# Adding the row constant where the scores leave PSUM, in a sparse graph attention kernel on 8 cores

## The chip, the cores and the metric

The kernel runs on 8 cores of one Trainium2 chip. Each core computes one graph of the batch, and no core talks to another. The metric is the device time of the slowest core, in microseconds.

## What is computed

```
h = relu(layernorm(x))                                  # 8 graphs x 1024 nodes x 64
q, k, v = h @ Wq + bq, h @ Wk + bk, h @ Wv + bv         # 8 heads of 64
s = einsum('bmhd,bnhd->bhmn', q, k) / sqrt(64) + edge_bias[edges]
s = leaky_relu(s, 0.2)
s = where(edges > 0, s, -1e9)
out = x + softmax(s) @ v (heads joined) @ Wp + bp
```

The edges are drawn with a density of 1/128, so a row has about 8 neighbours of 1024. All edges that exist have kind 1, so the edge bias is one number for each head.

## The kernel before, in words

The nodes are cut into 8 tiles of 128 queries. A tile has 8 groups of 16 queries; with 8 heads, a group fills 128 partitions (head x query). For each group the keys that any of its queries uses are gathered by matmuls with 0/1 selections (`onehot`, L1472) into 256 slots. Two groups form a pair, and there are 32 pairs, p = 0 to 31.

The scores of a pair are three matmuls for each of its two groups into a PSUM bank (`scores`, L1113 to L1116): mask, high and low part of the query. The part of the score that depends on the query row alone (query times key bias, plus the head's constants) is not in these matmuls. It is the row's constant `beta`, one number for each partition and group. It is computed in two halves, of 4 tiles each: a matmul (`fill_beta`, L1094), `pick_beta` (L1492) and `sum_beta` (L1498) on VectorE.

A score s that still lacks beta passes through these steps:

- take (`take_scores`, L1508, VectorE): out of PSUM into `w`, with the row maximum in `wmax`
- on every second step, for four columns (two pairs), three small VectorE operations: `shift_neg` (L1622), `shift` (L1638) and `a_bias` (L1641), which make of wmax and beta the leaky maximum and the two constants of the leaky line
- row operation (`line`, L897, GpSimd): `a_line` = 5 w + a_bias
- bend (`bend`, L1537, VectorE): `w` = max(w + shift, a_line), the leaky score less its maximum
- turned by TensorE (`turn_y`, L1139), exponential on ScalarE (`exp`, L1348), weighted sums (`weigh`, L1157), norm (`invert` L1523, `norm` L1530), turned back (L1164), projection (L1176)

The order on each engine is written out by hand: every engine has a function `step(s)`, run for s = -3 to 41, and each operation has a lag: the take of pair s, the row operation of pair s - 2, the bend of pair s - 3, the turn of s - 4, the weighted sums of s - 5, the norm of s - 6. Semaphores alone tie the engines together. Takes of pair p use one of two PSUM banks, so TensorE may write the scores of pair p once pair p - 2 is taken. VectorE's step is, in order: inverse, bend, norm, bend, the two takes, one selection piece of a later tile (`mark`, L1472), the first small operation, tile-wise counts and ranks (`count_used`, `take_ranks`), the neighbour sums of a block (`note_squares`, L1545), the second and third small operation, and one-off work.

GpSimd also splits the queries (`split_q`): q_hi (L918) and q_lo (L920, a subtraction of two SBUF tensors), and makes half-precision copies of keys (L905).

Of the kernel before, what the change touches and what calls it, by code (L numbers as in the profile page):

```python
# [8 lines left out]
ALU = mybir.AluOpType  # L9
ACT = mybir.ActivationFunctionType  # L10
AX_X = mybir.AxisListType.X
# [12 lines left out]
QSCALE = 1.0 / 8.0  # L24
UNIT = 2.0 ** -12
# [22 lines left out]
def preln_graph_attention(nc, x, x_by_tile, x_by_half, adj_both, weights, bias_rows, edge_bias, out):  # L48
# [14 lines left out]
    with ExitStack() as ctx, ExitStack() as fast:  # L63
# [3 lines left out]
        def sem(name):  # L67
# [75 lines left out]
        shift_neg = sb("shift_neg", [P, 2 * RING], F32, fast)  # L143
        shift = sb("shift", [P, 2 * RING], F32, fast)
        a_bias = sb("a_bias", [P, 2 * RING], F32, fast)
# [81 lines left out]
        (scores_ready, scores_taken, neg_ready, shift_ready, a_bias_ready, a_ready, y_ready, y_turned, probs_ready,  # L227
         nat_done, nat_copied, pv_done, den_inv_ready, o_normed, o_turned_done, o_copied, proj_done, x_res_in, x_added,
         vec_added, summed, out_done, flag_steps, flag_turned, kinds_known) = (sem(n) for n in (
            "scores_ready", "scores_taken", "neg_ready", "shift_ready", "a_bias_ready", "a_ready", "y_ready", "y_turned",  # L230
# [617 lines left out]
        def _(pool):  # L848
# [42 lines left out]
            def line(p, u):  # L891
# [3 lines left out]
                pool.wait_ge(a_bias_ready, p // 2 + 1)  # L895
                pool.nop(nofuse=True)
                nc.gpsimd.tensor_scalar(a_line[:, i % 4, :], w[:, i, :], 5.0, a_bias[:, i:i + 1], ALU.mult, ALU.add)\  # L897
# [381 lines left out]
        def _(act):  # L1279
# [157 lines left out]
        def _(dve):  # L1437
# [73 lines left out]
            def four(p):  # L1511

                at = slot(p, 0)
                cols = slice(at, at + 4)
                return cols, beta[:, p // PPT].rearrange("p u i -> p i u")[:, p % PPT:p % PPT + 2]

            def as_pairs(part, cols):
                return part[:, cols].rearrange("p (i u) -> p i u", u=2)
# [14 lines left out]
            def bend(p, u):  # L1533
# [3 lines left out]
                nc.vector.scalar_tensor_tensor(w[:, i, :], w[:, i, :], shift[:, i:i + 1], a_line[:, i % 4, :],  # L1537
                                               ALU.add, ALU.max).then_inc(y_ready, 1)
# [59 lines left out]
            def step(s):  # L1598
# [16 lines left out]
                pairs = p is not None and p % 2 == 1  # L1615
# [172 lines left out]
```

## Time and profile before

| what | value |
|---|---|
| three runs | 139.04, 140.40, 144.76 us; median 140.4 |
| profiled execution | 139.05 us |
| its span, slowest core | 137.2 us (cores: 135.6 to 137.2) |
| mean granted TensorE clock, cores 0 to 7 | 0.988 to 0.999 of full |
| busy: TensorE, VectorE, ScalarE, GpSimd | 121.9 (89%), 117.4 (86%), 94.9 (69%), 90.3 us (66%) |

The span is the time from the first to the last instruction on a core; the rest of the execution's time, 1.85 us, lies around it. Busy times are sums of the instructions' durations. On VectorE an instruction begins before the one ahead of it is through, so what an instruction costs its engine is the distance to the next start, and not its duration.

### The profile page before, as it was taken

To read this page: it belongs to the slowest core of one execution; us is meant where nothing else is said; L and a number is where in the kernel's file an instruction comes from. 1 tells how busy PE (TensorE), PEld (TensorE's weight loads), DVE (VectorE), ACT (ScalarE), POOL (GpSimd) and SP (SyncE) were. 2 spreads that over 40 slices of the span, in tenths; PEclk is the share of its full clock that TensorE was granted. 3 is DMA by queue.
4 is the path that set the end of the run, shared out by engine and by line. 5 is a ranking of instruction groups with operands and counts; after the bars stand their busy time and mean duration, and the time that the engine had idled before them with its cause. 6 is when DMAs were issued, how large, how long until landed. Compare 5 with 4: busy or idle time off the path is not lost.

```text
span 137.2 us, 4656 instructions; the slowest of 8 cores (135.6 to 137.2 us)
## 1 busy us (share of the span) xinstructions
PE 121.9 (89%) x1626; PEld 101.4 (74%) x1626; DVE 117.4 (86%) x477; ACT 94.9 (69%) x266; POOL 90.3 (66%) x159
## 2 busy tenths in 40 slices
PE   6979988999796959999997999989989999999960
PEld 2456765788595948897986878878978998988650
DVE  2688698989999999999989999999989799998610
ACT  3276689987855768789974597898918987536400
POOL 6951045898989678898898889888843626633000
PEclk9996899999999999999999999999999999999999
DMA  5799986258006200450027100000000000000001
GB/s 95 89 130 141 212 116 111 70 82 221 17 0 106 47 7 0 55 103 0 5 19 138 24 0 5 0 5 0 2 9 17 0 5 2 5 2 17 7 10 31
DMA packets 3232, 6.54 MB, mean 48 GB/s; under 512 B 1282, under 2 KB 1538, under 8 KB 3202
## 3 DMA queue, kind: packets, MB, share of 16 engines
q0 software_dynamic: 1296, 4.19, 20.7%
q1 hardware_dynamic: 1906, 1.97, 5.7%
q8 instruction: 15, 0.25, 0.8%
q14 instruction: 15, 0.12, 0.3%
HBM read 9.57 MB, written 0.79 MB: 75 GB/s over the span
## 4 chain that ended last, share of the span: by engine, by line
PE 43%; DVE 25%; POOL 14%; issue 10%; ACT 3%; DVEq 0%; POOLq 0%; ACTq 0%
PE bank L1157 8%; PE bank L1139 6%; DVE w L1508 5%; DVE onehot L1472 5%; PE bank L1164 4%; POOL a_line L897 4%; DVE w L1537 3%; PE bank L1115 3%; PE bank L1116 3%; PE bank L1113 3%; PE bank L1176 3%; PE bank L1050 3%; DVE shift_neg L1622 2%; PE bank L1064 2%; PE bank L967 2%
## 5 line engine op out<-in xcount | busy, mean ns | idle before, releaser
L897 POOL TENSOR_SCALAR a_line<-w,a_bias 128x256 f32<-128x256 f32 x64 | 35.8, 560 | 18.3 <-DVE a_bias L1641 13.1
L1537 DVE SCALAR_TENSOR_TENSOR w<-w,shift,a_line 128x256 f32<-128x256 f32 x64 | 34.7, 545 | 0.9 <-POOL a_line L897 0.9
L1508 DVE TENSOR_SCALAR_CACHE_REDUCE w<-bank 128x256 f32<-128x256 f32 x64 | 24.4, 416 | 2.2 <-PE bank L1116 2.0
L1311 ACT ACTIVATE t_sb<-bank 128x512 fp32r<-128x512 f32 x32 | 19.3, 612 | 7.6 <-PE bank L1129 6.2
L1157 PE MATMUL bank<-nat_sb,pt 128*64 128x65 f32 x512 | 22.0, 227 | 1.8 <-DVE o_norm L1530 1.8
L1115 PE MATMUL bank<-t_sb,q_hi 128*128 128x256 f32 x64 | 23.2, 365 | 0.0
L1348 ACT ACTIVATE pt<-bank 128x512 f32<-128x512 f32 x32 | 19.2, 599 | 4.2 <-PE bank L1139 4.1
L1157 PEld LDWEIGHTS bank<-nat_sb,pt 128*64 128x64 f32 x512 | 17.7, 137 | 4.1 <-issue 1.9
L920 POOL TENSOR_TENSOR q_lo<-q_full,q_hi 128x256 fp32r<-128x256 f32 x24 | 19.4, 807 | 2.0
L1139 PE MATMUL bank<-ident,w 128*128 128x128 f32 x128 | 19.6, 275 | 0.0
L1116 PE MATMUL bank<-t_sb,q_lo 128*128 128x256 f32 x64 | 17.9, 279 | 0.0
L1113 PE MATMUL bank<-mask_own,sel 128*128 128x256 bf16 x64 | 17.8, 277 | 0.0
L1472 DVE TENSOR_TENSOR onehot<-val,ranks_to 128x512 f16<-128x512 f16 x32 | 16.0, 510 | 0.0
L1371 ACT ACTIVATE o_turned<-bank 128x128 f32<-128x128 f32 x32 | 9.1, 285 | 8.7 <-PE bank L1164 8.6
L1139 PEld LDWEIGHTS bank<-ident,w 128*128 128x128 f32 x128 | 14.4, 140 | 0.7
L1363 ACT ACTIVATE adj_bf<-adj_bf 128x256 bf16<-128x256 bf16 x32 | 13.7, 428 | 0.0
L1341 ACT ACTIVATE q_full<-bank,q_bias_lo 128x256 f32<-128x256 f32 x24 | 10.1, 476 | 5.0 <-PE bank L1080 5.0
L1164 PE MATMUL bank<-ident,o_norm 128*128 128x128 f32 x32 | 10.0, 314 | 4.0 <-DVE out_sb L1566 1.5
L918 POOL TENSOR_SCALAR q_hi<-q_full 128x256 fp32r<-128x256 f32 x24 | 11.4, 474 | 2.7 <-ACT q_full L1341 1.9
L1050 PE MATMUL bank<-onehot,h_nl 128*128 128x256 f16 x64 | 12.3, 273 | 1.0 <-ACT t_sb L1311 0.6
L905 POOL TENSOR_SCALAR t<-t_sb 128x512 f16<-128x512 f32 x16 | 11.2, 701 | 2.7 <-ACT t_sb L1311 1.5
L1115 PEld LDWEIGHTS bank<-t_sb,q_hi 128*128 128x128 f32 x64 | 12.5, 195 | 0.3
(144 smaller groups left out, 268.1 us busy)
## 6 DMA issues: line engine op xcount, KB each, us to landing
adj_bf<-adj_both POOLq DMA_DIRECT2D x7, 512.0 KB, 7.5
adj_bf<-adj_both POOLq DMA_DIRECT2D x2, 256.0 KB, 8.5
stack_store<-h_stack SPq DMA_DIRECT2D x1, 512.0 KB, 6.8
wts<-weights SPq DMA_DIRECT2D x1, 386.0 KB, 5.5
wts<-weights SPq DMA_DIRECT2D x1, 260.0 KB, 4.6
x_rows<-x_by_tile SPq DMA_DIRECT2D x2, 128.0 KB, 2.8
x_res<-x_by_half SPq DMA_DIRECT2D x1, 256.0 KB, 4.6
out<-out_sb SPq DMA_DIRECT2D x8, 32.0 KB
```

Source lines behind the costliest of these rows:

```text
L897: nc.gpsimd.tensor_scalar(a_line[:, i % 4, :], w[:, i, :], 5.0, a_bias[:, i:i + 1], ALU.mult, ALU.add)\
L920: nc.gpsimd.tensor_tensor(lo, full, hi.bitcast(F32), ALU.subtract).then_inc(q_lo_ready, 1)
L1113: pe.matmul(dst, sel[:, g, :], mask_own[:, t % 2, 1 - g % 2], start=True, stop=False)
L1115: pe.matmul(dst, q_hi[:, y % 2, GPT * (t % 2) + g, :], keys, start=False, stop=False)
L1116: last = pe.matmul(dst, q_lo[:, y % 2, GPT * (t % 2) + g, :], keys, start=False, stop=True)
L1139: last = pe.transpose(turned_bank[:, P * (2 * u + k):P * (2 * u + k) + P], w[:, slot(p, u), P * k:P * k + P], ident[:, :])
L1157: last = pe.matmul(sums_bank(p)[rows, u, :], pt[:, p % 2, u, k, rows], nat_sb[:, p // PPT % 2, group(p, u), k, :], start=(k == 0), stop=(k ...
L1311: nc.scalar.activation(t_sb[:, t % 2].rearrange("p g t j -> p t g j")[:, 2 * f:2 * f + 2], keys_bank(t, f)[:, :].rearrange("p (t j g) -> p ...
L1348: nc.scalar.activation(pt[:, p % 2], turned_bank[:, :].rearrange("p (u k r) -> p u k r", u=2, k=2), ACT.Exp, scale=0.8).then_inc(probs_rea ...
L1472: nc.vector.tensor_tensor(onehot[:, t % 2, 2 * f:2 * f + 2], val[:, t % 2, 2 * f:2 * f + 2].unsqueeze(2).to_broadcast([P, 2, CAP, GPT]), r ...
L1508: nc.vector.tensor_scalar(w[:, i, :], row_banks[p % 2][:, SLOTS * u:SLOTS * u + SLOTS], 0.25, LEAST, ALU.mult, ALU.max, accum_out=wmax[:, ...
L1537: nc.vector.scalar_tensor_tensor(w[:, i, :], w[:, i, :], shift[:, i:i + 1], a_line[:, i % 4, :], ALU.add, ALU.max).then_inc(y_ready, 1)
```

## The change

The take now adds beta and no longer multiplies: `w` holds the full score (before: a quarter of the score without beta). Therefore the leaky maximum is one operation, `top` = max(0.2 wmax, wmax). The row operation becomes 0.2 w - top, the bend max(w - top, a_line), and the exponential loses its factor 0.8. Since the take needs beta, the sum over `same_h` and the first `pick_beta` and `sum_beta` move from the end of step 0 to the prologue and to the end of step -1. `top` stands where the first small operation stood, and GpSimd waits for it in place of the third.

```diff
 # take_scores
                 if u == 0:
                     if p >= RING:
                         dve.wait_ge(y_turned, p - RING + 1)
+                    if p % (PAIRS // 2) == 0:
+                        dve.wait_ge(beta_ready, p // (PAIRS // 2) + 1)
                     dve.wait_ge(scores_ready, p + 1)
-                nc.vector.tensor_scalar(w[:, i, :], row_banks[p % 2][:, SLOTS * u:SLOTS * u + SLOTS], 0.25, LEAST,
-                                        ALU.mult, ALU.max, accum_out=wmax[:, i:i + 1]).then_inc(scores_taken, 1)
+                nc.vector.tensor_scalar(w[:, i, :], row_banks[p % 2][:, SLOTS * u:SLOTS * u + SLOTS],
+                                        beta[:, t, u, p % PPT:p % PPT + 1], LEAST,
+                                        ALU.add, ALU.max, accum_out=wmax[:, i:i + 1]).then_inc(scores_taken, 1)
 # step on VectorE, after the selection piece
-                    if p % (PAIRS // 2) == 1:
-                        dve.wait_ge(beta_ready, p // (PAIRS // 2) + 1)
                     dve.wait_ge(scores_taken, 2 * p + 2)
-                    nc.vector.scalar_tensor_tensor(as_pairs(shift_neg, cols), as_pairs(wmax, cols), -5.0, beta_four,
-                                                   ALU.mult, ALU.subtract).then_inc(neg_ready, 1)
+                    nc.vector.scalar_tensor_tensor(top[:, cols], wmax[:, cols], LEAK, wmax[:, cols],
+                                                   ALU.mult, ALU.max).then_inc(top_ready, 1)
...
-                if pairs:
-                    dve.wait_ge(neg_ready, p // 2 + 1)
-                    nc.vector.scalar_tensor_tensor(shift[:, cols], wmax[:, cols], -1.0, shift_neg[:, cols],
-                                                   ALU.mult, ALU.min).then_inc(shift_ready, 1)
-                    dve.wait_ge(shift_ready, p // 2 + 1)
-                    nc.vector.tensor_tensor(as_pairs(a_bias, cols), as_pairs(shift, cols), beta_four, ALU.add)\
-                        .then_inc(a_bias_ready, 1)
...
-                if s == 0:
-                    dve.wait_ge(heads_begun, 3)
-                    nc.vector.tensor_reduce(head_rows[:, :], same_h[:, :], AX_X, ALU.add).then_inc(heads_ready, 1)
-                    dve.wait_ge(heads_ready, 1)
+                if s == -1:
                     pick_beta(0)
                     sum_beta(0)
 # line on GpSimd
-                pool.wait_ge(a_bias_ready, p // 2 + 1)
+                pool.wait_ge(top_ready, p // 2 + 1)
-                nc.gpsimd.tensor_scalar(a_line[:, i % 4, :], w[:, i, :], 5.0, a_bias[:, i:i + 1], ALU.mult, ALU.add)\
+                nc.gpsimd.tensor_scalar(a_line[:, i % 4, :], w[:, i, :], LEAK, top[:, i:i + 1], ALU.mult, ALU.subtract)\
 # bend
-                nc.vector.scalar_tensor_tensor(w[:, i, :], w[:, i, :], shift[:, i:i + 1], a_line[:, i % 4, :],
-                                               ALU.add, ALU.max).then_inc(y_ready, 1)
+                nc.vector.scalar_tensor_tensor(w[:, i, :], w[:, i, :], top[:, i:i + 1], a_line[:, i % 4, :],
+                                               ALU.subtract, ALU.max).then_inc(y_ready, 1)
 # exp on ScalarE
-                                     ACT.Exp, scale=0.8).then_inc(probs_ready, 1)
+                                     ACT.Exp).then_inc(probs_ready, 1)
```

The prologue now also holds `mark(1, 0)`, the sum over `same_h`, and `mark(1, 1)`, in this order.

VectorE at the start of the loop, before. The first two lines with `w,wmax` are the takes of pairs 0 and 1; `beta_pick` and `beta` are the constant's pick and sum:

```order
L1472 TENSOR_TENSOR onehot<-val,ranks_to 128x512
L1508 TENSOR_SCALAR w,wmax<-bank 128x256 x2
L1472 TENSOR_TENSOR onehot<-val,ranks_to 128x512
L1462 ISA val,val_max<-bank,used 128x64
L1462 ISA val_max 128x1
L1656 TENSOR_REDUCE head_rows<-same_h 128x1
L1492 SCALAR_TENSOR_TENSOR beta_pick<-bank,head_rows,same_q 128x512
L1498 TENSOR_REDUCE beta<-beta_pick 128x32
L1508 TENSOR_SCALAR w,wmax<-bank 128x256 x2
```


The same place with the change:

```order
L1471 TENSOR_TENSOR onehot<-val,ranks_to 128x512
L1491 SCALAR_TENSOR_TENSOR beta_pick<-bank,head_rows,same_q 128x512
L1497 TENSOR_REDUCE beta<-beta_pick 128x32
L1509 TENSOR_SCALAR w,wmax<-bank,beta 128x256 x2
L1471 TENSOR_TENSOR onehot<-val,ranks_to 128x512
L1461 ISA val,val_max<-bank,used 128x64
L1461 ISA val_max 128x1
L1509 TENSOR_SCALAR w,wmax<-bank,beta 128x256 x2
```


The pick and the sum now stand ahead of the first takes, and the sum over `same_h` has left this stretch.

VectorE around the end of step 7, where the neighbour sums lie between the small operations, before; `den_inv` begins step 8:

```order
L1508 TENSOR_SCALAR w,wmax<-bank 128x256 x2
L1472 TENSOR_TENSOR onehot<-val,ranks_to 128x512
L1622 SCALAR_TENSOR_TENSOR shift_neg<-wmax,beta 128x4
L1545 TENSOR_REDUCE neighbours<-square_sums 64x1 x4
L1638 SCALAR_TENSOR_TENSOR shift<-wmax,shift_neg 128x4
L1641 TENSOR_TENSOR a_bias<-shift,beta 128x4
L1523 RECIPROCAL den_inv<-bank 128x2
L1537 SCALAR_TENSOR_TENSOR w<-w,shift,a_line 128x256
```


The same place with the change:

```order
L1509 TENSOR_SCALAR w,wmax<-bank,beta 128x256 x2
L1471 TENSOR_TENSOR onehot<-val,ranks_to 128x512
L1612 SCALAR_TENSOR_TENSOR top<-wmax 128x4
L1538 TENSOR_REDUCE neighbours<-square_sums 64x1 x4
L1516 RECIPROCAL den_inv<-bank 128x2
L1530 SCALAR_TENSOR_TENSOR w<-w,top,a_line 128x256
```


Two of the three small operations are gone; what follows the neighbour sums is now the next step's inverse and bend.

## Rows read from the trace of the kernel before

**Rows 1.** The page, part 4: chain that ended last, by engine and line.

```profile
PE 43%; DVE 25%; POOL 14%; issue 10%; ACT 3%; DVEq 0%; POOLq 0%; ACTq 0%
PE bank L1157 8%; PE bank L1139 6%; DVE w L1508 5%; DVE onehot L1472 5%; PE bank L1164 4%; POOL a_line L897 4%; DVE w L1537 3%; PE bank L1115 3%; PE bank L1116 3%; PE bank L1113 3%; PE bank L1176 3%; PE bank L1050 3%; DVE shift_neg L1622 2%; PE bank L1064 2%; PE bank L967 2%
```

**Rows 2.** Busy time by stretch, 112 to 124 us: PE, PEld, DVE, ACT, POOL.

```profile
112.00:124.00 12.00, 11.93 (x166) 10.94 (x167) 11.58 (x59) 6.92 (x24) 6.68 (x12) 1.00 0.02 4
```

**Rows 3.** Groups by line, whole span: DVE row work: take, three small ones, bend.

```profile
L1508 DVE TENSOR_SCALAR_CACHE_REDUCE w<-bank 128x256 f32<-128x256 f32 x64 | 24.4, 416 | 2.2 <-PE bank L1116 2.0
L1622 DVE SCALAR_TENSOR_TENSOR shift_neg<-wmax,beta 128x4 f32<-128x4 f32 x16 | 5.9, 371 | 0.1
L1638 DVE SCALAR_TENSOR_TENSOR shift<-wmax,shift_neg 128x4 f32<-128x4 f32 x16 | 2.7, 168 | 0.5
L1641 DVE TENSOR_TENSOR a_bias<-shift,beta 128x4 f32<-128x4 f32 x16 | 4.7, 294 | 0.5
L1537 DVE SCALAR_TENSOR_TENSOR w<-w,shift,a_line 128x256 f32<-128x256 f32 x64 | 34.7, 545 | 0.9 <-POOL a_line L897 0.9
```

**Rows 4.** Waits: GpSimd's row operation for the third small one (us, times, longest).

```profile
POOL a_line L897 <- DVE a_bias L1641: 13.1, 11, 2.9
```

**Rows 5.** Chain in order of time: start, us, what; first, third, last place.

```profile
39.96 0.17 DVE shift L1638
40.32 0.14 DVE out_const L1651
...
87.68 0.17 DVE shift L1638
87.87 0.61 DVE a_bias L1641
...
100.72 0.17 DVE shift L1638
101.01 0.49 DVE out_sb L1566 x2
```

**Rows 6.** VectorE in order of time: one small operation, GpSimd busy, then idle.

```profile
46.70 0.69 DVE L1622 SCALAR_TENSOR_TENSOR shift_neg<-wmax,beta 128x4 f32<-128x4 f32 x1
...
111.72 0.16 DVE L1622 SCALAR_TENSOR_TENSOR shift_neg<-wmax,beta 128x4 f32<-128x4 f32 x1
```

**Rows 7.** GpSimd in order of time: the two-operand subtraction beside two small ones.

```profile
46.59 0.78 POOL L920 TENSOR_TENSOR q_lo<-q_full,q_hi 128x256 fp32r<-128x256 f32 x1
...
87.72 0.74 POOL L920 TENSOR_TENSOR q_lo<-q_full,q_hi 128x256 fp32r<-128x256 f32 x1
```

**Rows 8.** Groups by line: PSUM-sourced operations with and without a pointer operand.

```profile
L1482 DVE SCALAR_TENSOR_TENSOR q_lo<-bank,q_bias_lo,q_hi 128x256 fp32r<-128x256 f32 x8 | 3.4, 477 | 0.0
L1443 DVE SCALAR_TENSOR_TENSOR g_lo<-bank,g_hi 128x256 fp32r<-128x256 f32 x4 | 1.5, 411 | 0.0
```

**Rows 9.** VectorE in order of time: the same two lines, then bend and take.

```profile
11.00 0.76 DVE L1443 SCALAR_TENSOR_TENSOR g_lo<-bank,g_hi 128x256 fp32r<-128x256 f32 x2
...
18.38 0.87 DVE L1482 SCALAR_TENSOR_TENSOR q_lo<-bank,q_bias_lo,q_hi 128x256 fp32r<-128x256 f32 x2
...
52.28 0.49 DVE L1537 SCALAR_TENSOR_TENSOR w<-w,shift,a_line 128x256 f32<-128x256 f32 x1
52.70 0.41 DVE L1508 TENSOR_SCALAR_CACHE_REDUCE w<-bank 128x256 f32<-128x256 f32 x1
```

**Rows 10.** VectorE in order of time: the first score takes, beta, third pair.

```profile
22.44 0.42 DVE L1508 TENSOR_SCALAR_CACHE_REDUCE w<-bank 128x256 f32<-128x256 f32 x1 [0.51 <-PE bank L1116]
...
22.79 0.42 DVE L1508 TENSOR_SCALAR_CACHE_REDUCE w<-bank 128x256 f32<-128x256 f32 x1
...
24.67 0.69 DVE L1498 TENSOR_REDUCE beta<-beta_pick 128x32 f32<-128x512 f32 x1
...
27.81 0.42 DVE L1508 TENSOR_SCALAR_CACHE_REDUCE w<-bank 128x256 f32<-128x256 f32 x1 [0.56 <-PE bank L1116]
```

**Rows 11.** TensorE in order of time: the first mask gather inside the loop.

```profile
24.98 0.65 PE L1064 MATMUL bank<-onehot,adj_bf 128*32 128x64 f16 x32
```

More of the change, by code:

```diff
@@ L24 @@
 QSCALE = 1.0 / 8.0
+LEAK = 0.2
 UNIT = 2.0 ** -12
@@ L142, in preln_graph_attention @@
         wmax = sb("wmax", [P, 2 * RING], F32, fast)
-        shift_neg = sb("shift_neg", [P, 2 * RING], F32, fast)
-        shift = sb("shift", [P, 2 * RING], F32, fast)
-        a_bias = sb("a_bias", [P, 2 * RING], F32, fast)
+        top = sb("top", [P, 2 * RING], F32, fast)
         den_inv = sb("den_inv", [P, 2, 2], F32, fast)
@@ L1506, in take_scores @@
                         dve.wait_ge(y_turned, p - RING + 1)
+                    if p % (PAIRS // 2) == 0:
+                        dve.wait_ge(beta_ready, p // (PAIRS // 2) + 1)
                     dve.wait_ge(scores_ready, p + 1)
-                nc.vector.tensor_scalar(w[:, i, :], row_banks[p % 2][:, SLOTS * u:SLOTS * u + SLOTS], 0.25, LEAST,
-                                        ALU.mult, ALU.max, accum_out=wmax[:, i:i + 1]).then_inc(scores_taken, 1)
[L1511 to L1518, printed above, removed]
+                nc.vector.tensor_scalar(w[:, i, :], row_banks[p % 2][:, SLOTS * u:SLOTS * u + SLOTS],
+                                        beta[:, t, u, p % PPT:p % PPT + 1], LEAST,
+                                        ALU.add, ALU.max, accum_out=wmax[:, i:i + 1]).then_inc(scores_taken, 1)
             def invert(p):
@@ L1614, in step @@
                     mark(*due)
-                pairs = p is not None and p % 2 == 1
-                if pairs:
-                    cols, beta_four = four(p - 1)
-                    if p % (PAIRS // 2) == 1:
-                        dve.wait_ge(beta_ready, p // (PAIRS // 2) + 1)
+                if p is not None and p % 2 == 1:
+                    cols = slice(slot(p - 1, 0), slot(p - 1, 0) + 4)
                     dve.wait_ge(scores_taken, 2 * p + 2)
-                    nc.vector.scalar_tensor_tensor(as_pairs(shift_neg, cols), as_pairs(wmax, cols), -5.0, beta_four,
-                                                   ALU.mult, ALU.subtract).then_inc(neg_ready, 1)
+                    nc.vector.scalar_tensor_tensor(top[:, cols], wmax[:, cols], LEAK, wmax[:, cols],
+                                                   ALU.mult, ALU.max).then_inc(top_ready, 1)
                 t = tile(s, COUNT)
@@ L1635, in step @@
                     note_alone(n)
-                if pairs:
-                    dve.wait_ge(neg_ready, p // 2 + 1)
-                    nc.vector.scalar_tensor_tensor(shift[:, cols], wmax[:, cols], -1.0, shift_neg[:, cols],
-                                                   ALU.mult, ALU.min).then_inc(shift_ready, 1)
-                    dve.wait_ge(shift_ready, p // 2 + 1)
-                    nc.vector.tensor_tensor(as_pairs(a_bias, cols), as_pairs(shift, cols), beta_four, ALU.add)\
-                        .then_inc(a_bias_ready, 1)
                 n = block_of(s, PROJECT)
@@ L1739, in _ @@
             nc.vector.tensor_tensor(same_h[:, :], same_h[:, :], const_bank, ALU.mult).then_inc(heads_begun, 1)
-            for f in range(2):
-                mark(1, f)
+            mark(1, 0)
+            dve.wait_ge(heads_begun, 3)
+            nc.vector.tensor_reduce(head_rows[:, :], same_h[:, :], AX_X, ALU.add).then_inc(heads_ready, 1)
+            mark(1, 1)
+            dve.wait_ge(heads_ready, 1)
             for s in range(FIRST, LAST):
```

4 lines of the change are left out of this document (2 added, 2 removed).

## Prediction

> **What bounds the kernel now.** I read the chain that ended last first [rows 1]. TensorE holds 43% of the span, VectorE 25%, GpSimd 14%: no engine bounds the kernel alone. The reader should see two entries in it: "DVE w L1508", the score takes, has 5% of the span, and "DVE shift_neg L1622" has 2%. Read in order of time, the chain runs over VectorE in most of 28 to 54 us and in short pieces at 72 to 75, 86 to 91 and 98 to 101 us, over GpSimd at 54 to 71 us, and over TensorE nearly everywhere else after 75 us. From 101 us to the end it is TensorE's alone. In the late stretch [rows 2] the second look shows TensorE busy 11.93 of 12.00 us and VectorE 11.58: two engines in step, TensorE a little ahead as the bound. So VectorE time is worth its full price in perhaps a third of the span, and in the rest only what is left before another engine's limit.
>
> The third look is at the operations that the change touches [rows 3]: 64 takes of 416 ns, three small operations on 128x4 elements, 16 times each, of 371, 168 and 294 ns, and 64 bends of 545 ns. The fourth is who waits for the last of the three: GpSimd's row operation, 11 times, 13.1 us in all [rows 4]. That looks like a prize and is none: the bend, which needs GpSimd's result, waited only 0.9 us in all for it [rows 3]. GpSimd's idle time there ends at nothing that is late.
>
> **What the change removes.** Two of the three small operations go. What they really cost is not their durations but the time from the start of the second to the start of whatever follows the third, waits for their own results included. They stand complete on the chain in five places [rows 5]. In the first it is 40.32 - 39.96 = 0.36 us. In the last 101.01 - 100.72 = 0.29. In the third it is 0.80 (87.68 to the third one's end, 87.87 + 0.61 = 88.48), because the third one took 0.61 us in place of 0.16. The other two lie between the first and the last. Sum on the path: 4 x 0.33 + 0.80 = 2.1 us. The other eleven lie beside TensorE or GpSimd, which hide them.
>
> Why 0.61? The same operation's neighbour, the first small one, took 0.69 us at 46.70 and 0.16 us at 111.72 [rows 6]. In the first case GpSimd was in its two-operand subtraction, 46.59 to 47.37, and the small one ended at 47.39; in the third place of the chain the small one ended at 88.48 and GpSimd's subtraction at 87.72 + 0.74 = 88.46 [rows 7]. At 111.72 GpSimd had nothing to do. So these operations, with both inputs in SBUF, wait for GpSimd's current operation to end. The Trainium skill ("SBUF — State Buffer", Who interferes with whom) says the same: a VectorE instruction with two SBUF inputs and a GpSimd instruction that reads SBUF exclude one another for the whole instruction. By that rule the wait belongs to the pair of engines and not to the removed operation, and the next two-input operation, the bend, would take it over; that is a rival below.
>
> The operation that stays, now called top, has two SBUF inputs of the same size and the same place in the order, so I cost it at what the first one costs today, wait included. I take 0.45 of the 0.80 in the third place as a gain that may be handed on to the bend.
>
> **What the change adds.** Each take reads its constant from SBUF in place of an immediate. No row of this kernel has this very form, so I bound it. Two operations of one kind, 256 columns from PSUM, differ in that one has a pointer operand: 477 ns with it, 411 without [rows 8], so 0.066 us in duration. What counts is the distance between starts: a run of two takes 0.87 us with it and 0.76 without [rows 9], so 0.87 - 0.48 = 0.39 against 0.76 - 0.41 = 0.35, about 0.045 us more. The bend, again 256 columns with a pointer, stands 0.42 us before its successor [rows 9], against 0.35 for the take (22.79 - 22.44, [rows 10]): 0.075 us. Bounds: 0.045 and 0.075 us per take; nothing suggests a gain, as the operand is an extra read. I take 0.055, nearer to the row that also reads PSUM. On today's chain the takes hold 5% of 137.2 = 6.9 us, at 0.35 each about 20 of the 64. Cost on the path: 20 x 0.055 = 1.1 us (0.9 to 1.5).
>
> The remaining edits. GpSimd's row operation multiplies by 0.2 and subtracts, of the same form as before: nothing. The exponential without its factor: nothing. The row operation becomes ready some 0.3 to 1 us sooner, which shortens GpSimd's idle time and not the bend's.
>
> **The start.** The pick and the sum of beta move ahead of the first take. Beta now costs 0.69 us for the sum [rows 10] and as much for the pick, so some 1.4 us of work goes in front. VectorE waited 0.51 us there for the first scores, so the first take starts about 1.0 us later, at 23.5. Behind it in VectorE's queue are the last selection piece of the next tile, which ended at 23.64 and now ends near 24.75, and the second pair of takes, which comes out 0.1 to 0.2 us sooner, since beta no longer stands between. Who waits: the mask gather on TensorE, at 24.98 [rows 11], needs that selection piece, 0.2 us to spare. The third pair's takes were waiting for TensorE anyway, 0.56 us at 27.81 [rows 10]. I cost the start at nothing; if the cover of 0.2 us is gone (GpSimd holds the port once), it costs up to 0.5 us.
>
> **The sum.** The profiled execution took 139.05 us. Minus 2.1, plus 1.1, is -1.0; a little of it is lost to the next limit, since TensorE and GpSimd stand close behind: -0.9, so 138.15 on that execution's footing. That execution equals the lowest of the three shown runs (139.04), and their median is 140.4, on which footing it would be 139.5. I give 138.6, between the two and nearer to the first.
>
> **Rivals.**
> *The wait is handed on.* The bend, or TensorE, takes up all that is freed. For it: the rows on GpSimd's subtraction [rows 7], and TensorE as the bound from 101 us on. Against it: four of the five places on the chain have no such wait in the removed pair. Of 2.1 the third place's 0.45 goes, half of the rest goes to TensorE or GpSimd, and 1.1 is paid: 2.1 - 0.45 - 0.8 - 1.1 = -0.25, so it comes out 0.25 slower, 139.3 at the profiled footing, or no change. The rule of the Trainium skill's page "SBUF — State Buffer", told above, speaks for this rival.
>
> *VectorE turns out to bound nearly all of it.* Then all 16 pairs count: 16 x 0.36 = 5.8 saved, 64 x 0.055 = 3.5 paid, and of the third one's excess over 165 ns (294 - 165, 16 times, 2.1 us) most is saved too: a net 4.1, so 135.0. For it: VectorE at 11.58 of 12.00 us. Against it: TensorE's 11.93.
>
> *Slower: the constant's read is not overlapped.* Suppose a take with a pointer, followed by the read of its accumulator, lets nothing begin before it has ended: 0.416 + 0.066 = 0.48 between starts in place of 0.35, 0.135 more. On today's chain 20 x 0.135 = 2.7 against 2.1: +0.6. Over the whole load 64 x 0.135 = 8.6 against 5.8: +2.8. Between them, as VectorE would then bound more of the span: +1.7, so 140.8. It decides from 2.1 / 20 = 0.105 us per take on the path, or 0.36 / 4 = 0.09 by load. Against it: both rows with pointers stay under 0.08.
>
> **Chances.** Forecast 0.42, handed on 0.35, VectorE everywhere 0.10, slower 0.13. The range: the low end lies near the middle between forecast and 135.0, at 136.4, the high end takes in 140.8 and the upper footing, 141.2. Two per cent, 2.8 us, is about what a measurement of this kernel can tell from no change. Faster by more: the third case and the best of the forecast, 0.13. Slower by more: the worst part of the last case, 0.06. Within: 0.81.
>
> **What the profile after would show.** The takes at 0.46 to 0.49 us each in place of 0.416, starts of the two of a pair 0.39 to 0.42 us apart. One small operation x16, of about 0.37 us mean. VectorE's busy time lower by 7.4 (2.7 + 4.7) and higher by some 4 us, so near 114. The wait of GpSimd for it well below 13.1 us. If the wait is handed on, the bend's mean rises above 545 ns. The first take near 23.5 us, the mask gather within 0.3 us of 24.98. The prediction is wrong if the takes' starts come 0.10 us or more further apart, if the first score takes are later than 24 us, or if VectorE, with the same busy time as now, shows new idle time.

## The result and the profile after

The changed kernel takes 154.39 us (median of 4 runs, 154.21 to 155.47), the kernel before 141.13 on the same chip (4 runs, 139.04 to 144.76). The ratio is 1.107 with the interval 1.094 to 1.119: 10.7% slower. Here and below a ratio is taken over the executions in which no group of cores lagged at a lower clock, while the medians are of all executions, so a ratio is not the quotient of two medians. The forecast was 138.6 us, at most 141.2. Even the slower rival, 140.8, was far below what came. The profiled execution of the kernel after took 155.47 us, its slowest core's span is 153.8 us (the cores 151.0 to 153.8), against 139.05 and 137.2 before.

First the page of the kernel after: busy time and share of the span by engine, the slices, and the chain that ended last, by engine and by line.

```profile
PE 127.0 (83%) x1626; PEld 104.8 (68%) x1626; DVE 123.3 (80%) x445; ACT 96.1 (63%) x266; POOL 127.4 (83%) x159
...
POOL 7921059999999999999999999999999999999200
PEclk9999999999879999985799999999995999999999
...
POOL 52%; PE 16%; issue 12%; DMA 12%; DVE 5%; POOLq 1%; DVEq 0%; SPq 0%
POOL a_line L896 34%; POOL q_hi L917 7%; DMA wts<-weights 6%; DMA adj_bf<-adj_both 6%; POOL t L904 5%; PE bank L1156 4%; POOL q_lo L919 3%; PE bank L1138 3%; PE bank L1163 2%; DVE w L1509 2%; POOL adj_bf L849 2%; PE bank L1175 1%; POOL x_res L941 1%; PE bank L1114 1%; PE bank L1112 1%
```

GpSimd was busy for 66% of the span before and is now busy for 83%, in nearly every slice from 23 to 142 us. It holds 52% of the chain where it held 14% [rows 1], and one line alone, the row operation, holds 34%. The number of instructions on GpSimd is the same, so one of them became longer. The groups by line say which (count, then busy us and mean ns of one, then idle time ahead and who ended it).

```profile
L896 POOL TENSOR_SCALAR a_line<-w,top 128x256 f32<-128x256 f32 x64 | 76.3, 1200 | 0.7 <-DVE top L1612 0.5
L1530 DVE SCALAR_TENSOR_TENSOR w<-w,top,a_line 128x256 f32<-128x256 f32 x64 | 41.1, 643 | 12.4 <-POOL a_line L896 12.1
L1509 DVE TENSOR_SCALAR_CACHE_REDUCE w<-bank,beta 128x256 f32<-128x256 f32 x64 | 28.2, 475 | 2.0 <-PE bank L1115 2.0
...
L1612 DVE SCALAR_TENSOR_TENSOR top<-wmax 128x4 f32<-128x4 f32 x16 | 4.1, 253 | 0.1
```

The row operation on the same 128x256 elements takes 1200 ns in place of 560: 64 x 0.64 = 41 us more work on GpSimd. The bend, which waited 0.9 us in all for it [rows 3], now waits 12.1, and is longer itself, 643 ns in place of 545. The takes (475 ns for 416) and the one small operation (253 ns) are what was to be expected. GpSimd's own wait for the small operation fell from 13.1 us [rows 4] to 0.5, but this is no gain: it fell because GpSimd is never early any more.

The same stretches as before ([rows 2] has the last of them for the kernel before): span of the stretch, busy time of PE, PEld, DVE, ACT and POOL with counts, granted clock, DMA share, GB/s.

```profile
54.00:71.00 17.00, 12.26 (x181) 10.89 (x178) 13.25 (x40) 9.98 (x28) 16.61 (x20) 0.92 0.19 32
84.00:98.00 14.00, 11.64 (x177) 10.25 (x179) 12.06 (x44) 9.99 (x28) 13.75 (x17) 1.00 0.03 7
112.00:124.00 12.00, 9.82 (x135) 8.47 (x134) 9.88 (x38) 5.42 (x17) 11.70 (x13) 0.86 0.03 7
```

From 112 to 124 us TensorE was busy 11.93 of 12.00 us and VectorE 11.58 before. Now they are at 9.82 and 9.88, and GpSimd at 11.70. TensorE's granted clock in this stretch is 0.86 of full speed, which lies between the levels of 1.2 and 2.4 GHz, so part of the stretch, 116.0 to 119.4 us, ran at the lower one; before it was 1.00 [rows 2]. Ahead of it TensorE works in pieces with idle time between them: 12.26 of 17 us from 54 to 71, where the clock is 0.92 too, and 9.82 of 12 here. GpSimd and VectorE in order of time show the new beat, GpSimd first.

```profile
60.51 0.61 POOL L849 DMA_DIRECT2D adj_bf<-adj_both  x1
61.17 2.27 POOL L896 TENSOR_SCALAR a_line<-w,top 128x256 f32<-128x256 f32 x2
63.42 0.61 POOL L904 TENSOR_SCALAR t<-t_sb 128x512 f16<-128x512 f32 x1
...
65.45 1.44 POOL L941 TENSOR_TENSOR x_res<-x_res,out_const 128x512 f32<-128x512 f32 x1
```

```profile
62.36 0.70 DVE L1530 SCALAR_TENSOR_TENSOR w<-w,top,a_line 128x256 f32<-128x256 f32 x1 [0.90 <-POOL a_line L896]
...
65.69 1.22 DVE L1612 SCALAR_TENSOR_TENSOR top<-wmax 128x4 f32<-128x4 f32 x1
```

Two row operations take 2.27 us with no idle time before or behind them, and the bend stands idle for 0.90 us until the first has ended. The last row shows the known wait for GpSimd's operation [rows 6, 7] at its longest: 1.22 us for 128x4 elements, while the residual's addition on GpSimd ran to 66.89.

### The profile page after: what moved, and what is told of

Read it like the earlier page. It is cut to its first block, busy times and chain, and to the rows that moved or that the text cites. A ratio compares the mean times of both kernels' runs of the same rounds, so it can differ in the third digit from the quotient of the medians.

```text
span 153.8 us, 4622 instructions; the slowest of 8 cores (151.0 to 153.8 us)
## 1 busy us (share of the span) xinstructions
PE 127.0 (83%) x1626; PEld 104.8 (68%) x1626; DVE 123.3 (80%) x445; ACT 96.1 (63%) x266; POOL 127.4 (83%) x159
## 4 chain that ended last, share of the span: by engine, by line
POOL 52%; PE 16%; issue 12%; DMA 12%; DVE 5%; POOLq 1%; DVEq 0%; SPq 0%
POOL a_line L896 34%; POOL q_hi L917 7%; DMA wts<-weights 6%; DMA adj_bf<-adj_both 6%; POOL t L904 5%; PE bank L1156 4%; POOL q_lo L919 3%; PE bank L1138 3%; PE bank L1163 2%; DVE w L1509 2%; POOL adj_bf L849 2%; PE bank L1175 1%; POOL x_res L941 1%; PE bank L1114 1%; PE bank L1112 1%
## 5 line engine op out<-in xcount | busy, mean ns | idle before, releaser
L896 POOL TENSOR_SCALAR a_line<-w,top 128x256 f32<-128x256 f32 x64 | 76.3, 1200 | 0.7 <-DVE top L1612 0.5
L1530 DVE SCALAR_TENSOR_TENSOR w<-w,top,a_line 128x256 f32<-128x256 f32 x64 | 41.1, 643 | 12.4 <-POOL a_line L896 12.1
L1509 DVE TENSOR_SCALAR_CACHE_REDUCE w<-bank,beta 128x256 f32<-128x256 f32 x64 | 28.2, 475 | 2.0 <-PE bank L1115 2.0
L1114 PE MATMUL bank<-t_sb,q_hi 128*128 128x256 f32 x64 | 24.4, 383 | 0.0
L1138 PE MATMUL bank<-ident,w 128*128 128x128 f32 x128 | 20.9, 289 | 0.0
L919 POOL TENSOR_TENSOR q_lo<-q_full,q_hi 128x256 fp32r<-128x256 f32 x24 | 18.2, 760 | 2.0
L1471 DVE TENSOR_TENSOR onehot<-val,ranks_to 128x512 f16<-128x512 f16 x32 | 17.5, 556 | 0.0
L1138 PEld LDWEIGHTS bank<-ident,w 128*128 128x128 f32 x128 | 15.3, 147 | 0.8
L1115 PEld LDWEIGHTS bank<-t_sb,q_lo 128*128 128x128 f32 x64 | 13.1, 205 | 0.0
L1354 ACT ACTIVATE nat_sb<-bank 128x256 f32<-128x256 f32 x32 | 12.4, 388 | 0.1
```

The costliest lines, as they stand in the source:

```text
L896: nc.gpsimd.tensor_scalar(a_line[:, i % 4, :], w[:, i, :], LEAK, top[:, i:i + 1], ALU.mult, ALU.subtract)\
L919: nc.gpsimd.tensor_tensor(lo, full, hi.bitcast(F32), ALU.subtract).then_inc(q_lo_ready, 1)
L1114: pe.matmul(dst, q_hi[:, y % 2, GPT * (t % 2) + g, :], keys, start=False, stop=False)
L1115: last = pe.matmul(dst, q_lo[:, y % 2, GPT * (t % 2) + g, :], keys, start=False, stop=True)
L1138: last = pe.transpose(turned_bank[:, P * (2 * u + k):P * (2 * u + k) + P], w[:, slot(p, u), P * k:P * k + P], ident[:, :])
L1471: nc.vector.tensor_tensor(onehot[:, t % 2, 2 * f:2 * f + 2], val[:, t % 2, 2 * f:2 * f + 2].unsqueeze(2).to_broadcast([P, 2, CAP, GPT]), r ...
```

## The experiments

Theory A: GpSimd does the pair multiply, subtract slower than the pair multiply, add, whatever surrounds it. The other letters are the rivals, as the expectations name them. Each result stands beside a run of the kernel before on the same chip; "cores" is the median over all cores' spans in the compared runs, 136.2 us for the kernel before in every comparison.

### Only the subtraction, in the kernel before

```
-   ...(a_line[...], w[:, i, :], 5.0, a_bias[:, i:i + 1], ALU.mult, ALU.add)
+   ...(a_line[...], w[:, i, :], 5.0, a_bias[:, i:i + 1], ALU.mult, ALU.subtract)
-   nc.vector.tensor_tensor(as_pairs(a_bias, cols), as_pairs(shift, cols), beta_four, ALU.add)
+   nc.vector.scalar_tensor_tensor(as_pairs(a_bias, cols), as_pairs(shift, cols), -1.0, beta_four,
+                                  ALU.mult, ALU.subtract)
```

> The kernel before, with one pair of edits: the third small operation makes the constant with the opposite sign, and GpSimd's row operation subtracts it (multiply, subtract) where it added it (multiply, add). Order, data, queue and number of operations are those of before. In the changed kernel that row operation took 1200 ns on average where it took 560. Theory A, the pair of operations multiply-subtract is itself slow on GpSimd: the row operation takes about 1140 ns here too, and the kernel lands at 150 to 156 us. Theory B, the shared read path (a different phase of the two engines) or theory C, the other numbers in w, made it slow: the row operation stays at 530 to 560 ns and the time within 1% of before.

Measured: 174.45 us (172.62 to 177.89) against 139.23, ratio 1.24. The page's groups of this kernel:

```profile
L897 POOL TENSOR_SCALAR a_line<-w,a_bias 128x256 f32<-128x256 f32 x64 | 81.3, 1270 | 7.1 <-DVE a_bias L1641 1.1
L1537 DVE SCALAR_TENSOR_TENSOR w<-w,shift,a_line 128x256 f32<-128x256 f32 x64 | 33.2, 520 | 28.6 <-POOL a_line L897 28.4
```

With takes, start and number as before, and the small operations too but for the form of the third (240 ns mean for 294), the row operation takes 1270 ns. Theory A holds, and the change's other parts are not needed for it. That this kernel is 20 us slower than the changed one was new, and is taken up below.

### The change with the addition in place of the subtraction

```
-   ...(a_line[...], w[:, i, :], LEAK, top[:, i:i + 1], ALU.mult, ALU.subtract)
+   ...(a_line[...], w[:, i, :], -LEAK, top[:, i:i + 1], ALU.mult, ALU.add)
-   (bend)  ALU.subtract, ALU.max)
+   (bend)  ALU.subtract, ALU.min, reverse0=True)
-   (exponential)  ACT.Exp)
+   (exponential)  ACT.Exp, scale=-1.0)
```

The scores' negative is carried, and the exponential turns the sign back: the kernel computes the same.

> The changed kernel, with GpSimd's row operation turned back to multiply-add: it forms -0.2 w + top, the bend forms min(top - w, that) with its first subtraction reversed, and the exponential takes scale -1. The result is the same, one small operation stays, takes read their constant, and the start is the changed one. Theory A: the row operation falls back to 530 to 560 ns and the time to 138 to 140 us; what is left against before is the rest of the change, which my sum put at -0.9 us. Theory B (phase on the shared path): the phases are those of the changed kernel, so the time stays above 150 us. Theory C (the numbers in w): they are the changed kernel's, so it stays above 150 us too.

Measured: 136.84 us (136.03 to 137.19) against 139.23, ratio 0.9845 (0.9758 to 0.9931), and once more as its own repetition, below. Page, groups and stretch of this kernel, and the same stretch of the kernel before:

```profile
PE 121.5 (90%) x1626; PEld 101.6 (75%) x1626; DVE 115.5 (85%) x445; ACT 94.9 (70%) x266; POOL 90.0 (67%) x159
...
L896 POOL TENSOR_SCALAR a_line<-w,top 128x256 f32<-128x256 f32 x64 | 36.1, 574 | 16.3 <-DVE top L1612 14.6
L1530 DVE SCALAR_TENSOR_TENSOR w<-w,top,a_line 128x256 f32<-128x256 f32 x64 | 36.0, 567 | 0.1
```

```profile
84.00:98.00 14.00, 14.00 (x202) 12.72 (x199) 13.39 (x53) 12.90 (x40) 12.46 (x20) 1.00 0.01 3
```

```profile
84.00:98.00 14.00, 13.19 (x192) 11.55 (x189) 13.56 (x52) 12.16 (x37) 12.29 (x21) 1.00 0.01 2
```

The kind of one operation, with the signs that go with it in the bend and the exponential, is all that separates 154.4 from 136.8 us. The row operation is at 574 ns, the bend waits for nothing, and TensorE is busy without a hole where it had 13.19 of 14.00 us before. This version beats both kernels; it is called the fast kernel below.

### Which pairs are slow

At the end of GpSimd's queue, when all else there is done, twenty operations on 128x256 elements, two of each kind.

```
+   nc.gpsimd.tensor_scalar(a_line[:, 0, :], w[:, 0, :], 5.0, a_bias[:, 0:1], ALU.mult, ALU.add)
+   nc.gpsimd.tensor_scalar(a_line[:, 2, :], w[:, 0, :], 5.0, a_bias[:, 0:1], ALU.mult, ALU.subtract)
...
```

> The kernel before, with 20 more operations at the end of GpSimd's queue, when VectorE has little left to do: ten forms of the same 128x256 operation, each twice, in the order multiply 5-add, multiply 5-subtract, multiply 0.2-add, multiply 0.2-subtract, add-multiply, subtract-multiply (constant first), multiply-subtract with both numbers in the instruction, multiply-max, add-subtract, add-add. They write into a buffer that nobody reads any more. Theory A in its narrow form: only multiply-add is fast, about 0.5 us, all others about 1.1. In a wider form: every pair with a subtraction is slow and the others are fast. Theories B and C: all take about 0.5 us. The value 5 or 0.2 should make no difference in any of them.

GpSimd of this kernel in order of time. The rows are, in this order, the first or second of: 5.0 multiply, add (L951); 5.0 multiply, subtract (L955); 0.2 multiply, add (L959); 0.2 multiply, subtract (L963); add, multiply (L967); subtract, multiply (L971); multiply, subtract with two immediates (L975); multiply, maximum (L979); add, subtract (L983); add, add (L987).

```profile
127.49 0.48 POOL L951 TENSOR_SCALAR a_line<-w,a_bias 128x256 f32<-128x256 f32 x1 [1.74 <-DVE w L1578]
...
128.64 1.15 POOL L955 TENSOR_SCALAR a_line<-w,a_bias 128x256 f32<-128x256 f32 x1
...
131.13 0.48 POOL L959 TENSOR_SCALAR a_line<-w,a_bias 128x256 f32<-128x256 f32 x1
...
132.28 1.15 POOL L963 TENSOR_SCALAR a_line<-w,a_bias 128x256 f32<-128x256 f32 x1
...
134.77 0.47 POOL L967 TENSOR_SCALAR a_line<-w,a_bias 128x256 f32<-128x256 f32 x1
...
135.91 1.15 POOL L971 TENSOR_SCALAR a_line<-w,a_bias 128x256 f32<-128x256 f32 x1
...
138.39 1.09 POOL L975 TENSOR_SCALAR a_line<-w 128x256 f32<-128x256 f32 x1
...
140.75 1.14 POOL L979 TENSOR_SCALAR a_line<-w,a_bias 128x256 f32<-128x256 f32 x1
...
143.24 1.16 POOL L983 TENSOR_SCALAR a_line<-w,a_bias 128x256 f32<-128x256 f32 x1
...
145.73 1.15 POOL L987 TENSOR_SCALAR a_line<-w,a_bias 128x256 f32<-128x256 f32 x1
```

Of the seven pairs only the two of multiply and add take 0.48 us. The other five take 1.07 to 1.16, with both numbers in the instruction too, and add with add among them. So it is the multiply-add that is fast, more than the subtraction that is slow.

### The parts of the change that the prediction priced

The pointer in the takes alone: a one-column tile that holds 0.25 takes the place of the number.

```
-   nc.vector.tensor_scalar(w[:, i, :], row_banks[...], 0.25, LEAST,
+   nc.vector.tensor_scalar(w[:, i, :], row_banks[...], quarter[:, 0:1], LEAST,
```

> The kernel before, in which each of the 64 takes reads its factor 0.25 from a one-column tile in SBUF and no longer from the instruction. It prices the pointer operand alone. In the profile of the changed kernel a take lasts 475 ns and two takes start 0.41 us apart, against 416 ns and 0.35. If the pointer is the cause: 470 to 480 ns here, and 0.5 to 2 us more in all (0.06 us times 20 takes on the chain to 0.06 times some 35). If VectorE is hidden where TensorE bounds: under 1 us. If the added constant itself (add in place of multiply) costs: 416 ns stays.

Measured: 141.12 us, ratio 1.0151 (1.006 to 1.0242); cores 137.6 against 136.2, so 1.4 us slower. The group in this kernel:

```profile
L1509 DVE TENSOR_SCALAR_CACHE_REDUCE w<-bank,quarter 128x256 f32<-128x256 f32 x64 | 28.2, 475 | 2.5 <-PE bank L1117 1.7
```

The two small operations alone: without the second and third, the row operation and the bend read `shift_neg`. So the minimum with the negative row maximum, and the constant in the row operation's offset, are left out.

```
-   pool.wait_ge(a_bias_ready, p // 2 + 1)
+   pool.wait_ge(neg_ready, p // 2 + 1)
-   (second and third small operation)
```

> The kernel before, with the second and the third small operation left out and nothing else changed: GpSimd's row operation and the bend read the first one's result in their place, so the leaky maximum is not computed and the output is not the reference's. It prices the two operations that the change removes, without pointer takes and without the moved start. Prediction's own term: 2.1 us off the path, so 1.5% faster. If VectorE bounds nearly everywhere: 4 to 6 us, 3 to 4%. If the wait is handed on to the bend: under 1 us, and the bend's mean rises well above 545 ns. From the cores of the second experiment (about 133 against 136 us, with the pointer's 1.3 us paid) I now expect 4 us.

Measured: 137.57 us, ratio 0.9879 (0.9806 to 0.9953); cores 134.5 against 136.2, 1.7 us faster. In time, this kernel's core 1 was 2.4 us ahead of the same core of the kernel before at the take of pair 9, and 1.1 us behind it at the take of pair 13. The place, GpSimd first and then VectorE, each in order of time:

```profile
57.82 1.26 POOL L942 TENSOR_TENSOR x_res<-x_res,out_const 128x512 f32<-128x512 f32 x1
59.18 1.35 POOL L897 TENSOR_SCALAR a_line<-w,shift_neg 128x256 f32<-128x256 f32 x2
```

```profile
59.69 0.49 DVE L1537 SCALAR_TENSOR_TENSOR w<-w,shift_neg,a_line 128x256 f32<-128x256 f32 x1 [1.74 <-POOL a_line L897]
```

VectorE came early and stood idle for 1.74 us, until GpSimd had added the residual and done its row operation. TensorE had nothing to do meanwhile, and then worked at the lower level of its clock. Two stretches of the same core (PE first, granted clock behind POOL):

```profile
58.50:60.50 2.00, 0.01 (x1) 0.01 (x1) 0.69 (x2) 1.36 (x3) 1.80 (x3) 1.00 0.20 39
60.90:64.30 3.40, 3.27 (x23) 2.62 (x19) 2.89 (x12) 1.71 (x6) 3.04 (x5) 0.50 0.00 0
```

Seven of the eight cores of this profile show both, some 2 us without a matmul between 58 and 62 us and 3.4 us at 0.50 of full clock that begin at 60.7 to 62.9 us. Neither the kernel before nor the fast kernel has a stretch at the lower clock between 53 and 130 us, on any core of its profiles. At half speed 3.4 us hold 1.7 us of TensorE's work less (an estimate), as much as the whole gain measured here. So part of what VectorE gained was lost to GpSimd, and part to TensorE's clock; no run divides the two.

The start alone: the pick and the sum of beta ahead of the first take, as in the change.

> The kernel before, in which the sum over same_h and the first pick and sum of beta stand where the change puts them: ahead of the first take. It prices the moved start alone. Prediction's own term: nothing, at most 0.5 us, with the first take about 1.0 us later than 22.44. Rival: the mask gather on TensorE waits for the selection piece and everything behind it is later, 1 us or more.

Measured: 141.52 us, ratio 0.996 (0.9863 to 1.0056); cores 136.3 against 136.2. It costs nothing that can be told from noise, as forecast.

### Why the subtraction cost 20 us more in the kernel before than in the changed one

Theory D: the two small operations, which the changed kernel has not. They were taken out of the first experiment.

```
(the first experiment, without the second and third small operation)
+   ...(a_line[...], w[:, i, :], 5.0, shift_neg[:, i:i + 1], ALU.mult, ALU.subtract)
```

> The first experiment's kernel (GpSimd's row operation subtracts, 174 us) with the second and third small operation left out as in the fifth; the output is not the reference's. The changed kernel had the same slow row operation and took 154 us. Theory D: with GpSimd as the bound, the two small operations stand in a ring of GpSimd and VectorE (row operation, bend, takes, small operations, row operation), and the wait of each small operation for GpSimd's current one makes the ring longer; without them the time falls to 155 to 160 us. Theory E: the changed kernel's other numbers or its pointer takes make the difference, and this one stays at 170 or above. Row operation at 1140 to 1270 ns in both.

Measured: 175.34 us, ratio 1.2569 (1.2449 to 1.2689). Theory D falls. What was left of the row operation's differences was its number, 5.0 before and 0.2 after (theory F). It was tried in four kernels. The number alone in the kernel before:

```
-   ... 5.0, a_bias[:, i:i + 1], ALU.mult, ALU.add)
+   ... 0.2, a_bias[:, i:i + 1], ALU.mult, ALU.add)
```

> The kernel before, with the number 5.0 in GpSimd's row operation replaced by 0.2 and nothing else (the leaky line gets another slope, so the output is not the reference's). Seen in the profiles so far: in every kernel built from before, GpSimd stands still some 0.09 to 0.10 us ahead of and behind each row operation (median between two row operations 94 ns); in the changed kernel and in the second experiment's it starts the next one 15 ns before the last one's recorded end. Some 7 us of GpSimd time per run. Theory F: the gap comes with the number in the instruction; then it is gone here, and the kernel gains 1 to 2 us. Theory G: it comes from something else that the two families differ in (semaphores, the reading of other tiles, the order); then the gap stays at 94 ns and the time is that of before within 0.5%.

Measured: 139.97 us, ratio 1.0021 (0.9976 to 1.0066). The idle pieces of 0.1 us around GpSimd's row operations are gone, and the time is the same.

The fast kernel with -5.0 in place of -LEAK, and the same kernel repeated unchanged beside it. With -5.0 the row operation's slope is not the reference's.

> The second experiment's kernel (GpSimd adds, one small operation, 136.8 us), with -5.0 in place of -0.2 in GpSimd's row operation; the output is not the reference's. Theory F: the gaps of 94 ns come back, and 1 to 2 us with them. Theory G: no gaps, 136 to 137 us.

> The second experiment's kernel once more, on this chip and in more rounds, as the base for the two before it: 1.5 to 2.5% faster than before.

Measured: 139.21 us with -5.0, ratio 0.9962 (0.9905 to 1.0019), cores 134.6; 136.88 us with -0.2, ratio 0.9785 (0.9713 to 0.9858), cores 133.1. The number is worth 1.5 us in this kernel. The group with -5.0:

```profile
L1530 DVE SCALAR_TENSOR_TENSOR w<-w,top,a_line 128x256 f32<-128x256 f32 x64 | 32.7, 514 | 3.1 <-POOL a_line L896 2.9
```

The bend, which stood idle for 0.1 us in all with -0.2, does so for 3.1, 2.9 of it for GpSimd.

The first experiment with 0.2 in place of 5.0 (the leaky slope is then not the reference's):

> The first experiment's kernel (before, GpSimd's row operation subtracts, 174 us, standstills of 0.1 us around each), with 0.2 in place of 5.0 in that operation; the output is not the reference's. If the number explains the 20 us between the first experiment and the changed kernel: no standstills, the second row operation of a pair back from 1.43 to 1.14 us, and 153 to 157 us. If other parts of the change do: 170 us or more.

Measured: 157.59 us, ratio 1.1311 (1.1206 to 1.1417), cores 154.3 against 170.4 with 5.0 and 151.8 in the changed kernel. So 16.1 of the 18.6 us between them are the number's; 2.5 us are left to the rest of the change. Two groups of this kernel, and its GpSimd in order of time:

```profile
L897 POOL TENSOR_SCALAR a_line<-w,a_bias 128x256 f32<-128x256 f32 x64 | 77.1, 1213 | 1.1 <-DVE a_bias L1641 0.9
L1537 DVE SCALAR_TENSOR_TENSOR w<-w,shift,a_line 128x256 f32<-128x256 f32 x64 | 41.3, 646 | 12.5 <-POOL a_line L897 12.3
```

```profile
64.08 2.27 POOL L897 TENSOR_SCALAR a_line<-w,a_bias 128x256 f32<-128x256 f32 x2
```

The same with 5.0 (the first experiment):

```profile
64.45 2.67 POOL L897 TENSOR_SCALAR a_line<-w,a_bias 128x256 f32<-128x256 f32 x2
```

The bend that starts inside each of these pairs, with 0.2 and then with 5.0:

```profile
65.26 0.70 DVE L1537 SCALAR_TENSOR_TENSOR w<-w,shift,a_line 128x256 f32<-128x256 f32 x1 [1.02 <-POOL a_line L897]
```

```profile
65.62 0.49 DVE L1537 SCALAR_TENSOR_TENSOR w<-w,shift,a_line 128x256 f32<-128x256 f32 x1 [1.18 <-POOL a_line L897]
```

Two row operations take 2.67 us with 5.0 and 2.27 with 0.2. Of the 0.40 us the idle piece between them is 0.1. The rest is who comes first. With 5.0 the bend slips into the 0.1 us: it starts at 65.62, the second row operation at 65.68. The bend, which reads `w` and `a_line`, is not held up (0.49 us here, 520 ns mean), and the second row operation is: 1.44 us in place of 1.14 (1270 ns mean over all). With 0.2 the second row operation starts first, at 65.20; the bend is the one held up (0.70 us here, 646 ns mean) and GpSimd runs through (1.14 us here, 1213 ns mean). That two such operations hold each other up fits [rows 7]. The Trainium skill ("SBUF — State Buffer", SBUF: two separate sides) puts it so that whichever of the two starts first gets the shared pair of ports for the whole instruction, and the other fully blocks. The traces agree on who is held up, and differ on how long: with 0.2 the bend ended at 65.96, while the row operation ahead of it ran on to 66.34. So here the slow row operation held the bend up for only a part of its time. Where GpSimd is the bound, it costs less that the bend waits.

Which numbers do it, by groups of four at the end of GpSimd's queue:

> The kernel before, with nine groups of four row operations at the end of GpSimd's queue, each group of the form multiply-add with another number: 5.0, 0.2, 1.0, 4.9, 0.25, 3.0, -5.0 with the constant from SBUF, then 5.0 and 0.2 with 0.0 in the instruction. The four of a group wait for nothing, so the distance of their starts less their durations is the standstill. If it goes by size: 0.1 us for 5.0, 4.9, 3.0 and -5.0, none for 0.2, 0.25 and perhaps 1.0. If it goes by the number's form (few digits in binary): 0.1 us for 5.0, 1.0, 0.25, 3.0 and -5.0, none for 0.2 and 4.9. Every operation lasts 0.48 us.

GpSimd of this kernel in order of time: the first two of 5.0 (L951, 952) and of 0.2 (L956, 957), then the second and third of 4.9 (L967, 968) and of 3.0 (L977, 978).

```profile
125.64 0.48 POOL L951 TENSOR_SCALAR a_line<-w,a_bias 128x256 f32<-128x256 f32 x1 [1.74 <-DVE w L1583]
126.22 0.48 POOL L952 TENSOR_SCALAR a_line<-w,a_bias 128x256 f32<-128x256 f32 x1
...
127.94 0.48 POOL L956 TENSOR_SCALAR a_line<-w,a_bias 128x256 f32<-128x256 f32 x1
128.40 0.48 POOL L957 TENSOR_SCALAR a_line<-w,a_bias 128x256 f32<-128x256 f32 x1
...
132.40 0.48 POOL L967 TENSOR_SCALAR a_line<-w,a_bias 128x256 f32<-128x256 f32 x1
132.97 0.48 POOL L968 TENSOR_SCALAR a_line<-w,a_bias 128x256 f32<-128x256 f32 x1
...
136.53 0.48 POOL L977 TENSOR_SCALAR a_line<-w,a_bias 128x256 f32<-128x256 f32 x1
136.98 0.48 POOL L978 TENSOR_SCALAR a_line<-w,a_bias 128x256 f32<-128x256 f32 x1
```

The seven groups with the constant from SBUF take 0.48 us each, but the next one starts 0.57 us later with 5.0, 4.9 and -5.0, and 0.46 us later with 0.2, 0.25, 1.0 and 3.0. The two groups with 0.0 in the instruction take 0.40 us and not the expected 0.48, and their starts are 0.49 us apart with 5.0 and 0.37 with 0.2. So the difference goes with the number's size, the change being somewhere between 3.0 and 4.9. Why is open.

### A cover that was none

The fast kernel with the residual's addition on GpSimd, 1.45 us at once, cut in four pieces at four steps, since the experiment with one small operation had lost its lead there.

> The second experiment's kernel, in which GpSimd's one addition of the constant to the residual rows (128x512, 1.4 us, at step 10, in the stretch where GpSimd has no idle time) is cut into four of 128x128, at steps 10, 18, 26 and 34. Same result. The fifth experiment showed the bend waiting 1.7 us behind that addition. If GpSimd bounds 45 to 70 us here too: 0.5 to 1 us faster than the repeat in this call; if TensorE bounds after 70 us anyway and takes it back: no difference.

Measured: 137.7 us, ratio 0.984 (0.9765 to 0.9914), cores 132.9 against 133.1 for the fast kernel: no difference. In the fast kernel that addition is hidden.

## Why the prediction was wrong

**The step that failed** is this one: "GpSimd's row operation multiplies by 0.2 and subtracts, of the same form as before: nothing." The row operation is of the same form by its operands and shape, not by its pair of operations, and the pair sets the price: 1200 ns in place of 560. No row of the kernel before shows GpSimd doing a multiply and a subtract. So the cost should have been bounded by the nearest rows, as was done for the pointer, instead of set to nothing. The two-operand subtraction on as many elements stood in [rows 7] with 0.74 to 0.78 us. As an upper end that gives 64 x (0.76 - 0.56) = 12.8 us of GpSimd work. GpSimd had 90.3 of 137.2 us busy and some 5 of 12 us free late, so that end alone would have opened a slower case, though still too small a one: the true 41 us exceed it three times. The prediction had itself read the chain over GpSimd from 54 to 71 us, yet GpSimd appears nowhere among its rivals as an engine that becomes the bound.

**What followed from it** is counted in the chain: GpSimd 52% where it had 14%, the bend's wait 12.1 us where it had 0.9. GpSimd's wait for the small operation fell well below 13.1 us as forecast, but for another reason: GpSimd was now the late one. Against the fast kernel, which differs in the pair and the signs that go with it, the cores' spans are 151.8 and 133.5 us: 18.3 us.

**The takes** were right: 475 ns (0.46 to 0.49 forecast), the first two start at 23.76 and 24.17, 0.41 us apart (0.39 to 0.42). On its own this part costs 1.4 us, for 1.1 (0.9 to 1.5) forecast. The rival in which nothing overlaps the read of the constant needed 0.10 us per take and falls: it is 0.06.

**The two removed operations** bring 1.7 us on their own, for 2.1 forecast, and not the 5.8 us and more of the rival in which VectorE bounds nearly everything; part of the gain was lost again on the way, as shown above. **The start** costs nothing that shows, as forecast, with the first take at 23.76 for 23.5 (22.3 to 23.8 by core, before 21.2 to 22.4). The cover of 0.2 us was gone, though: TensorE stood 0.82 us for the selection piece ahead of the mask gather, which began at 25.28, 0.3 us later than before. The experiment with the start alone bounds what that costs at about 0.1 us.

```profile
23.76 0.48 DVE L1509 TENSOR_SCALAR_CACHE_REDUCE w<-bank,beta 128x256 f32<-128x256 f32 x1
...
24.17 0.48 DVE L1509 TENSOR_SCALAR_CACHE_REDUCE w<-bank,beta 128x256 f32<-128x256 f32 x1
```

**The handed-on wait** can't be told apart in the changed kernel, where all waits are GpSimd's. In the fast kernel the bend's mean rose from 545 to 567 ns (554 in the repeat), 64 x 0.022 = 1.4 us at most, so part of it may be real there. It didn't eat the gain.

**The small operation that stays** took 253 ns mean, for about 370 forecast. **VectorE's busy time** is 123.3 us and not 114: 64 x (643 - 545) = 6.3 us of the difference is the bend waiting for GpSimd's operations. With the fast pair it is 115.5.

**The sum, without the failed step.** The parts alone give +1.4 (takes), -1.7 (small operations), +0.1 (start), +0.4 (the number, within its uncertainty): +0.2 us. Together, in the fast kernel, they give -2.7 and, repeated, -3.1 us of the cores' spans, where -0.9 was forecast. So the parts do not add. The runs show some of how it comes about. With VectorE freed alone, VectorE waits for GpSimd (1.74 us in one place), and TensorE then runs at half its clock for 3.4 us, which the fast kernel does not do. With GpSimd's idle pieces gone alone, the time is unchanged. In the fast kernel, with VectorE freed, the same idle pieces cost 1.5 us. The other part of the difference, some 1.5 us, was not divided further. The stretch at half clock, 1.7 us by the estimate above, would cover it. The takes' cost may also be smaller when the small operations are gone, but no run has just these two parts.

Not tried: the changed kernel with its VectorE work as before, to see how much of its 18.3 us is the lower granted clock of TensorE (0.952 to 0.984 by core, before 0.987 to 0.999) and how much GpSimd's load itself.

## What to carry to other kernels

Before an operation is priced "as before", compare every field of it: engine, shape, operands, both operations and the numbers; one that no row shows is bounded from both sides, even if it looks trivial. On GpSimd try to keep a two-step operation at multiply and add, which alone was fast among the pairs tried, and move a sign elsewhere (into the number, a reversed operand, the exponential's scale), which showed no cost here. An engine that has only a third of its span idle and feeds another at every step is a bound in waiting, and belongs among the rivals.

## What the runs showed of the hardware

- GpSimd, `tensor_scalar` on 128x256 f32: multiply with add 0.48 us in either order; the other five pairs tried 1.07 to 1.16 us, among them add with add and multiply with maximum. Multiply with add and both numbers in the instruction: 0.40 us.
- The same operation with 5.0, 4.9 or -5.0 is followed by 0.1 us of idle time that 0.2, 0.25, 1.0 and 3.0 do not have. It was worth nothing in the kernel before, 1.5 us in the fast one, and 16 us where GpSimd is the bound.
- Idle time of 0.1 us decides who goes first: with it the bend takes 520 ns and GpSimd's row operation 1270, without it 646 and 1213. The bend that starts 0.06 us after the slow row operation takes 0.70 us and ends 0.38 us before it.
- TensorE, after 2.0 us without a matmul in one experiment, was granted half its clock for 3.4 us on seven of eight cores.
- VectorE, a take from PSUM with accumulator: a pointer for the number makes it 475 ns in place of 416, and the distance to the next 0.41 in place of 0.35 us.
